# Class token's key and value products taken in plain float32 from unsplit panels, behind the token loop; more buffers and another order of steps at the loop's end

## The chip, the cores and the metric

The kernel runs on the 8 cores of one Trainium2 chip, the same program on each, every core with 4 of the 32 images. The time is the device time in microseconds (us) of the slowest core; less is better. The engines of a core have their own instruction queues and run them in order: PE (TensorE, matmuls; its weight loads are PEld in the profile), DVE (VectorE), ACT (ScalarE), POOL (GpSimd) and SP (SyncE, which here only issues DMAs). They meet through semaphores.

## The reference

```
h = tok(log_dt, Lambda, x)                     # 32 images x 128 tokens x 1024
h = concat([cls_tok, h], axis=1)               # 129 rows: the class token first
n = layernorm(h)
q, k, v = n @ wq.T, n @ wk.T, n @ wv.T         # 32 query heads, 8 key/value heads, size 32
q, k = rope(q), rope(k)
h = h + softmax(causal(q k^T / sqrt(32))) v @ wo.T
h = h + layernorm(h) @ (sum_k alphas_k * bases_k).T
```

`tok` is a state-space kernel: a sum over 64 complex modes of a weight times exp(mode * position), for each of the 128 tokens. All is float32. The class token is the same for all images, and it stands at position 0, where the rotation is the identity. So its normed row, its key (256 numbers) and its value (256 numbers) are each computed once per core. The kernel subtracts the class token's key from every key, and its value from every value; a score then is relative to the class token's score, and the value is added back behind the softmax.

## The kernel before

A float32 product that must be exact is split here: a matrix is kept as a high part (rounded to float32r) and a low part (matrix minus high part), and `three` sums high x high, high x low and low x high. The weights come in 14 panels of 1024 x 256: panel 0 is the value panel, panel 1 the key panel, 2 to 5 the queries, 6 to 9 the output projection, 10 to 13 the last linear layer. A panel lands in one of two buffers (`stage0`, `stage1`), ACT writes its high part, and DVE or POOL its low part; only then may the buffer take the next panel. The high and low parts of panels 0 and 1 are `w0` and `w1`.

**The prelude and its token loop.** Of 16 steps (`STEPS`) each makes 8 tokens of all images. In step i DVE and POOL write four products (L676, L677, L416, L417), DVE adds two of them (L680), PE multiplies (L718), ACT copies the result out of PSUM (L493) to one of `XK` = 3 buffers, and SP stores it to DRAM (L336). PE may write a result when the one two steps earlier is copied out. In between, other work is put behind a fixed step: the four row tiles of 128 tokens (t = 1 to 4; t = 0 is the class token, 32 equal rows) are read back from DRAM, normed and transposed. For t = 0, 1, 2 this happens in the loop: ACT takes sum and squares (L507, L515), POOL the power -1/2 (L404, `p_rstd`), ACT norms (L524), PE transposes (L737), ACT writes the high part (`high_parts`, L487) and DVE the low part (`low_parts`, L663). Tuples as `START`, `TURN_AFTER`, `HIGH_AFTER`, `SPLIT_AFTER`, `ROWS_AFTER` say behind which step a piece stands. The first two read-back tiles lie in `wfs`, the buffers through which the last layer's weights go to DRAM, so their load waits for those stores.

**The end of the loop.** DVE's queue ends with the low part of the key panel (L682, 128 x 2048, both inputs in SBUF; it sets `key_low`) and the low parts of tile 1. POOL's ends with `p_rstd` of tile 2 and the low part of the value panel (L422, 128 x 2048), which waits for `key_low`.

**The transformer.** `schedule()` writes out one list of steps, and each engine walks through it and takes what is its own. Steps named below: `ns`/`n` are statistics and norm of tiles 3 and 4 (called 2 and 3 there; DVE L1177 and L1194, with the power on POOL L1043), `x` their transposes (PE L1352, ACT L1115, DVE L1251), `ck` and `cv` the class token's key and value products (24 matmuls each, through L1318), `ckt` and `cvt` their transposes to a column (PE L1364), `kp` the part of the key product that needs tiles 1 and 2 only (24 matmuls for each of two blocks), `k` the rest of it, `q` the queries, `v` the values. On PE the order is: transposes of tile 2, `ck`, `kp 0`, `x 2`, `kp 1`, `x 3`, `cv`, `ckt`, `cvt`, `k 0`, `k 1`, `q 0`, and on. The key's bank is written by `kp` and finished by `k`.

SP loads panel n of the transformer as soon as panel n - 2's low part is taken (L1009). From `v 0` on the attention of 8 units begins, with the output projection and the last layer put in between; no line of it is touched by the change.

## Time and profile before

| what | us |
| --- | --- |
| median of 3 runs | 319.14 |
| lowest, highest | 318.44, 319.16 |
| profiled execution: span of the slowest core (core 3) | 317.7 |
| spans of the 8 cores | 312.5 to 317.7 |
| PE busy on core 3 | 264.6 (83%) |
| DVE, ACT, POOL busy on core 3 | 206.6, 163.5, 153.3 |

The span runs from a core's first instruction to its last; the time of a run also holds what lies around it, here 319.14 - 317.7 = 1.4 us beside the median. All times of rows are us from the span's start on core 3 unless a core is named. A busy share is an average over stages: up to about 80 us the core is in the token loop, where PE is at work about half of the time, and from about 85 us PE has hardly a gap for 90 us. What matters for the change are the 25 us around that border.

```profile
PE   0076539766599999999998599999999989999996
DVE  0999978799845744376949977896897654321111
ACT  2799906288606040047868768877987624200000
POOL 3478989999810475831596672100010437660000
PEclk9998556799789999999999979999999999999999
```

Each digit is a slice of 7.9 us: tenths of busy time, and in the last row tenths of full speed of PE's granted clock.

### The profile page before, as it was taken

The numbers are of one execution on the slowest core, as the hardware profiler recorded it, in microseconds if no ns is written. First come the engines' busy times: TensorE is split into PE (matmuls) and PEld (weight loads), VectorE is DVE, ScalarE is ACT, GpSimd is POOL, SyncE is SP. The second block draws the span as 40 slices with busy tenths as digits, with TensorE's granted clock in tenths as the row PEclk, the third lists the DMA queues.
The fourth block names the chain that finished last, engine by engine and source line by source line (L and its number), as shares of the span: only waits on it lengthen the run. The fifth ranks groups of instructions, "written<-read, shape, count | busy, mean of one in ns | idle before, by whom it ended". The sixth has DMA issues, their size and how long they took to land.

```text
span 317.7 us, 7669 instructions; the slowest of 8 cores (312.5 to 317.7 us)
## 1 busy us (share of the span) xinstructions
PE 264.6 (83%) x3084; PEld 238.5 (75%) x3084; DVE 206.6 (65%) x373; ACT 163.5 (51%) x446; POOL 153.3 (48%) x127
## 2 busy tenths in 40 slices
PE   0076539766599999999998599999999989999996
PEld 0076528666499988997876378877887879999996
DVE  0999978799845744376949977896897654321111
ACT  2799906288606040047868768877987624200000
POOL 3478989999810475831596672100010437660000
PEclk9998556799789999999999979999999999999999
DMA  5938988774572572303123124000000030511111
GB/s 111 375 133 290 358 270 267 219 246 124 129 244 88 144 274 112 134 0 110 37 120 134 33 100 135 2 2 0 3 3 0 2 132 2 182 38 50 35 50 52
DMA packets 17203, 37.66 MB, mean 119 GB/s; under 512 B 9840, under 2 KB 12432, under 8 KB 13840
## 3 DMA queue, kind: packets, MB, share of 16 engines
q1 hardware_dynamic: 15872, 28.76, 28.5%
q0 software_dynamic: 1152, 8.39, 7.4%
q8 instruction: 25, 0.41, 0.5%
q14 instruction: 10, 0.08, 0.1%
q10 hardware_dynamic: 144, 0.02, 0.0%
HBM read 24.57 MB, written 8.40 MB: 104 GB/s over the span
## 4 chain that ended last, share of the span: by engine, by line
PE 65%; DVE 10%; POOL 9%; ACT 6%; issue 5%; DMA 5%; DVEq 0%; ACTq 0%; POOLq 0%
PE pI L1318 35%; PE pS L1318 16%; PE pT L1423 4%; PE pS L1412 2%; PE pO L1440 2%; DMA logdt<-in_log_dt 2%; POOL work L416 2%; POOL after_queries L1053 2%; DMA wfs<-x_tok 2%; POOL C L385 2%; ACT pr L1139 1%; PE pI L1352 1%; POOL work L417 1%; DMA x_tok<-xk 1%; PE pW L718 1%
## 5 line engine op out<-in xcount | busy, mean ns | idle before, releaser
L1139 ACT ACTIVATE pr<-pr,top 128x128 f32<-128x128 f32 x128 | 49.5, 394 | 22.9 <-DVE top L1264 22.9
L1318 PE MATMUL pI<-w,th 128*128 128x256 f32 x208 | 39.2, 288 | 1.3 <-DVE x L1303 1.2
L698 PE MATMUL pW<-pick,base 128*128 128x32 bf16 x768 | 21.1, 184 | 22.4 <-POOL pick L367 17.6
L698 PEld LDWEIGHTS pW<-pick,base 128*128 128x128 bf16 x768 | 20.5, 102 | 22.9 <-POOL pick L367 17.7
L1303 DVE TENSOR_TENSOR x<-pI,x 128x256 f32<-128x256 f32 x37 | 15.5, 420 | 31.5 <-PE pI L1318 31.5
L718 PE MATMUL pW<-work 128*64 128x64 f32 x512 | 21.2, 243 | 16.4 <-DVE work L680 8.4
L1318 PEld LDWEIGHTS pI<-w,th 128*128 128x128 f32 x208 | 32.3, 191 | 2.5 <-DVE x L1303 1.5
L718 PEld LDWEIGHTS pW<-work 128*64 128x64 f32 x512 | 19.1, 155 | 18.1 <-issue 14.9
L1091 POOL TENSOR_TENSOR rs<-rs,rope 128x512 f32<-128x512 f32 x9 | 15.5, 1721 | 31.1 <-DVE rs L1205 19.2
L1318 PE MATMUL pI<-w,tl 128*128 128x256 f32 x104 | 29.4, 282 | 0.0
L1318 PE MATMUL pI<-wh,th 128*128 128x256 f32 x96 | 28.9, 301 | 0.0
L1151 ACT ACTIVATE pt<-pT 128x512 f32<-128x512 f32 x32 | 18.9, 591 | 19.1 <-PE pT L1423 15.9
L1318 PE MATMUL pI<-wl,th 128*128 128x256 f32 x96 | 27.7, 288 | 0.0
L1318 PE MATMUL pI<-wh,tl 128*128 128x256 f32 x96 | 27.6, 288 | 0.0
L1080 POOL COPY last_tokens<-rec 128x512 f32<-128x512 f32 x8 | 6.8, 854 | 37.2 <-DVE rec L1272 37.2
L1139 ACT ACTIVATION_READ_ACCUMULATOR pr<-pr,top 128x1 f32 x128 | 24.7, 193 | 0.0
L1264 DVE TENSOR_REDUCE top<-pr 128x4 f32<-128x516 f32 x32 | 22.1, 691 | 1.1
L1260 DVE TENSOR_TENSOR pr<-pS,mask 128x512 f32<-128x512 f32 x32 | 21.5, 672 | 2.0 <-PE pS L1412 2.0
L1423 PE MATMUL pT<-ident,pr 128*128 128x128 f32 x128 | 19.7, 276 | 2.9 <-ACT pt L1151 2.7
L1318 PEld LDWEIGHTS pI<-wh,th 128*128 128x128 f32 x96 | 18.9, 197 | 3.7 <-issue 3.7
L1318 PE MATMUL pI<-th,w 128*128 128x512 f32 x64 | 20.8, 396 | 0.0
L1318 PEld LDWEIGHTS pI<-w,tl 128*128 128x128 f32 x104 | 19.9, 191 | 0.0
(245 smaller groups left out, 776.3 us busy)
## 6 DMA issues: line engine op xcount, KB each, us to landing
stage<-in_panels SPq DMA_DIRECT2D x10, 1024.0 KB, 6.2
base<-in_bases POOLq DMA_DIRECT2D x8, 1024.0 KB, 9.6
wf<-wfs SPq DMA_DIRECT2D x4, 1024.0 KB, 6.7
stage<-wf SPq DMA_DIRECT2D x4, 1024.0 KB, 4.9
x<-x_tok SPq DMA_DIRECT2D x4, 512.0 KB, 9.9
out_tokens<-x SPq DMA_DIRECT2D x16, 128.0 KB, 1.8
x_tok<-xk SPq DMA_DIRECT2D x10, 128.0 KB, 4.0
wfs<-x_tok SPq DMA_DIRECT2D x2, 512.0 KB, 4.3
```

The source lines that it names most:

```text
L385: G_.tensor_tensor(t[:], t[:], mpart("C"), ALU.mult).then_inc(scaled, 1)
L698: last = nc.tensor.matmul(pW[n % 2 if n < LATE else 1][:, i, OB * b:OB * (b + 1)], base[n % NBASE][:, b, P * i:P * (i + 1)], pick[:, NPART ...
L718: last = nc.tensor.matmul(pK[i % 2][64 * r:64 * r + NB * NA, q * NBT:(q + 1) * NBT], G[u][:, h * NB * NA:(h + 1) * NB * NA], b[u][:, h * N ...
L1080: nc.gpsimd.tensor_copy(recb.rearrange("p (m j d) -> p m j d", m=4, j=4), rec[u % 2][:].rearrange("p (j m) -> p m j", m=4).unsqueeze(3) .b ...
L1091: nc.gpsimd.tensor_tensor(both(rs[r % 2][:]), both(rs[r % 2][:]), sin, ALU.mult).then_inc(sin_done, 1)
L1139: last = nc.scalar.activation(v, v, ACT.Exp, scale=-1.0, bias=top[par][:, 4 * j + m:4 * j + m + 1], accum_out=sums[par][:, 4 * j + m:4 * j ...
L1151: nc.scalar.activation(pt[j][:], pT[:], ACT.Copy).then_inc(pt_copied, 1)
L1260: V_.tensor_tensor(v, four(pS[j]), mask[:].unsqueeze(1).broadcast_to([P, 4, T]), ALU.add).then_inc(masked, 1)
L1264: V_.tensor_reduce(tops(top[par], j), with_zero(pr[par], j), AX.X, ALU.min).then_inc(top_ready, 1)
L1303: V_.tensor_tensor(res, bank[:, 0:PW], res, ALU.add).then_inc(item_taken, 1)
L1318: last = nc.tensor.matmul(out, lhs(a, i), rhs(b, i), start=(i == blocks.start and k == 0), stop=(i == blocks.stop - 1 and k == 2))
L1423: last = nc.tensor.transpose(pT[:, m * T:(m + 1) * T], pr[u % 2][:, c:c + T], ident[:])
```

## The change

- `ck` and `cv` no longer use the split panels and 24 matmuls. They take the unsplit panel out of `stage`, and the class token's normed column as 32 equal columns (`c32`), in plain float32. Block i of 8 goes to the 32 output rows 32 * (i mod 4), so four column groups hold four partial sums, each in 32 equal rows. `ckt` and `cvt` sum them by a product with `share` (1/32 everywhere); `cvt` also makes the full value row. 8 matmuls each, in banks of their own (`pT`, `pO`). The low part of the class token's column in the loop is gone.
- On PE both products now stand straight behind the transposes of tile 2, then `kp 0`, `ckt`, `cvt`, `kp 1`, all of `x 2` and `x 3`, `k 0`. `k` gets a wait for the low parts of `x 3`.
- DVE's queue: low parts of tile 1 before the key panel's low part, low parts of tile 2 before the statistics. POOL: the value panel's low part no longer waits for `key_low`; two small memsets stand later. SP: a panel's load also waits until the unsplit product has been taken.
- In the loop: four buffers for the results (`XK`), own buffers for the first rows, and other steps for loads, stores, panels and norms.

What stands in the queues at the three places that the prediction speaks of, without the parts that are alike:

DVE, from the last step of the token loop on, before (`pG`, `work` are the loop's; `w<-stage` is the key panel's low part, `tl` the low part of a tile, `BN_STATS` the statistics of a tile):

```order
L680 TENSOR_TENSOR work<-pG,work 128x512 [waits p_g2_ready,p_g1_ready]
L682 TENSOR_TENSOR w<-stage,w 128x2048 [waits split_high]
L663 TENSOR_TENSOR tl<-pW,th 128x16x32 [waits p_high_ready] x2
L1153 UNCONDITIONAL_BRANCH
L1177 BN_STATS stats<-xn 128x6 [waits p_multiplied,rows_loaded0]
```

and now:

```order
L680 TENSOR_TENSOR work<-pG,work 128x512 [waits p_g2_ready,p_g1_ready]
L665 TENSOR_TENSOR tl<-pW,th 128x16x32 [waits p_high_ready] x2
L683 TENSOR_TENSOR w<-stage,w 128x2048 [waits split_high]
L1168 UNCONDITIONAL_BRANCH
L665 TENSOR_TENSOR tl<-pW,th 128x16x32 [waits p_high_ready] x2
L1192 BN_STATS stats<-xn 128x6 [waits p_multiplied,rows_loaded0]
```

Tile 1's low parts moved ahead of the key panel's, tile 2's ahead of the statistics.

POOL, from the last step of the token loop on, before (`w<-stage` is the value panel's low part):

```order
L417 TENSOR_TENSOR work<-U,phase 128x512
L404 TENSOR_TENSOR p_rstd<-p_var,minus_half 128x1 [waits p_var_ready]
L422 TENSOR_TENSOR w<-stage,w 128x2048 [waits p_key_panel_low,split_high]
L1029 UNCONDITIONAL_BRANCH
L1036 MEMSET pr 128x16 [waits tok_stored2,tok_stored1,p_turned,tok_stored0,const_loaded]
```

and now:

```order
L415 TENSOR_TENSOR work<-U,phase 128x512
L402 TENSOR_TENSOR p_rstd<-p_var,minus_half 128x1 [waits p_var_ready]
L419 TENSOR_TENSOR w<-stage,w 128x2048 [waits split_high]
L1043 UNCONDITIONAL_BRANCH
L1052 TENSOR_TENSOR rstd<-mv,minus_half 128x1 [waits var_ready,const_loaded]
```

The wait of the value panel's low part for `p_key_panel_low` is gone.

PE, from the last transposes of the loop to the second `kp`, now (`c` is the column `c32`; `pT` is the value's bank, `pO` the key's; 15 more rows of the first `kp` are left out):

```order
L740 MATMUL pW<-ident,rows 128x128 x3
L1378 MATMUL pT<-stage,c 32x256 [waits panel_loaded0,p_high_ready,const_loaded]
L1378 MATMUL pT<-stage,c 32x256 x7
L1378 MATMUL pO<-stage,c 32x256 [waits panel_loaded1,p_high_ready]
L1378 MATMUL pO<-stage,c 32x256 x7
L1335 MATMUL pS<-th,w 128x4x64 [waits p_evicted,p_low_ready,p_key_panel_low]
...
L1384 MATMUL pO<-share,last_tokens 128x2 [waits share_ready,item_taken]
L1384 MATMUL pT<-share,last_tokens 128x2 [waits share_ready,item_taken]
L1387 MATMUL pT<-last_tokens,share 128x256
L1335 MATMUL pS<-th,w 128x4x64 [waits p_evicted,p_low_ready,p_key_panel_low]
```

Before, `ck` stood there with 24 matmuls, and `x 2`, `x 3` and the 24 of `cv` between the two `kp` and behind them.

The diff, without declarations and renumbered semaphore values:

```diff
@@ -47,3 +47,3 @@
 STEPS = H // HC
-XK = 3
+XK = 4
 QUARTER = STEPS // 4
@@ -110,13 +110,12 @@
     START = (0, 2 * QUARTER - 1, 3 * QUARTER - 1)
-    SQUARE, NORM, RSTD = 1, 2, 5
-    TURN_AFTER = (8, 11, STEPS - 1)
-    HIGH_AFTER = (8, 12, STEPS - 1)
-    LOW_AFTER = 11
+    SQUARE, NORM, RSTD = 1, (2, 2, 3), 5
+    TURN_AFTER = (8, 10, STEPS - 1)
+    HIGH_AFTER = (8, 11, STEPS - 1)
     after = lambda i, lag: [t for t, first in enumerate(START) if min(first + lag, STEPS - 1) == i]
     before = lambda i, lag: [t for t, first in enumerate(START) if min(first + lag, STEPS) == i]
-    PANEL_AFTER = (0, 1)
-    SPLIT_AFTER = (9, 5)
+    PANEL_AFTER = (3, 0)
+    SPLIT_AFTER = (10, 4)
     CHUNK_AFTER = {2: LATE, 5: LATE + 1}
-    STORE_AFTER = {1: 2, 6: 3}
-    ROWS_AFTER = {4: 0, 9: 1, 12: 2}
+    STORE_AFTER = {5: 2, 10: 3}
+    ROWS_AFTER = {4: 0, 8: 1, 12: 2}
     A_QUARTERS = {1: 1, 4: 2, 7: 3}
@@ -182,3 +181,3 @@
 
-        rows = [mem["xn"][0]] + [wfs[t % 2][:].rearrange("p i n -> p (i n)")[:, 0:D] for t in range(2)]
+        rows = [mem["xn"][0]] + [sb(f"rows{t}", [P, D]) for t in range(2)]
         unused = D1a
...
@@ -325,3 +323,2 @@
 
-                    sp.wait_ge(wf_stored[q % 2], 32)
                     load_rows(sp, mem, io, steps, rows[q + 1], rows_loaded[q])
...
@@ -420,6 +418,5 @@
             pool.wait_ge(mem["split_high"], 2)
-            pool.wait_ge(key_low, 1)
             G_.tensor_tensor(mem["w0"][:, 1].rearrange("p i n -> p (i n)"), mem["stage"][0][:],
                              mem["w0"][:, 0].rearrange("p i n -> p (i n)").bitcast(F32),
-                             ALU.subtract).then_inc(mem["split_low"], 2)
+                             ALU.subtract).then_inc(mem["split_low"], 1)
 
@@ -485,2 +482,7 @@
                     act.wait_ge(turned, 2 * t + half + 1)
+                    if t == 0:
+                        nc.scalar.activation(mem["c32"][:, 4 * half:4 * half + 4],
+                                             pX[half][:, 0:4 * CW].rearrange("p (i c) -> p i c", i=4)[:, :, 0],
+                                             ACT.Copy).then_inc(high_ready, 1)
+                        continue
                     high, _, source = tile_parts(t, half)
@@ -518,3 +520,3 @@
                     nc.scalar.activation(var[r], squares[r], ACT.Identity, bias=signs[r, 10:11]).then_inc(var_ready, 1)
-                for t in after(i, NORM):
+                for t in (t for t, first in enumerate(START) if first + NORM[t] == i):
                     r = tile_rows(t)
@@ -665,4 +667,2 @@
             for i in range(STEPS):
-                if i == LOW_AFTER:
-                    low_parts(0)
                 u = i % DEEP
@@ -680,2 +680,3 @@
                 V.tensor_tensor(G[u], pG[:], G2[u], ALU.add).then_inc(g_ready, 1)
+            low_parts(1)
             dve.wait_ge(mem["split_high"], 1)
@@ -684,3 +685,2 @@
                             ALU.subtract).then_inc(key_low, 1)
-            low_parts(1)
             mem["low_of_last_rows"] = lambda: low_parts(2)
@@ -731,3 +731,6 @@
 
-                        need(pe, low_ready, 2 * (t - 1) + half + 1)
+                        if t == 1:
+                            pe.wait_ge(high_ready, half + 1)
+                        elif t == 2:
+                            pe.wait_ge(low_ready, half + 1)
                         r = tile_rows(t)
@@ -771,4 +774,4 @@
     o = lambda b, half, *panels: [("o", p, b, half) for p in panels]
-    s = [("ns", 2), ("n", 2), ("ns", 3), ("ck",), ("kp", 0), ("n", 3)] + x(2) + [("kp", 1)] + x(3) + [("split", 2)]
-    s += [("cv",), ("ckt",), ("cvt",), ("low", 2), ("k", 0), ("split", 3), ("k", 1), ("q", 0), ("low", 3), ("q", 1)]
+    s = [("ns", 2), ("cv",), ("ck",), ("kp", 0), ("n", 2), ("ckt",), ("cvt",), ("kp", 1), ("ns", 3), ("n", 3)] + x(2) + x(3)
+    s += [("split", 2), ("low", 2), ("k", 0), ("split", 3), ("k", 1), ("q", 0), ("low", 3), ("q", 1)]
     s += [("split", 4), ("q", 2), ("low", 4), ("q", 3), ("v", 0), ("v", 1)]
...
@@ -1005,3 +1013,9 @@
 
-                sp.wait_ge(split_low, n - 1)
+                if n == K_PANEL + 2:
+                    sp.wait_ge(mem["key_panel_low"], 1)
+                else:
+                    sp.wait_ge(split_low, max(n - 2, 1))
+                if n - 2 in (V_PANEL, K_PANEL):
+
+                    sp.wait_ge(item_ready, ITEM["cv" if n - 2 == V_PANEL else "ck",] + 1)
                 need(sp, sum_ready, min(n - 2, F_PANEL - 1) - O_PANEL + 1)
@@ -1031,7 +1045,2 @@
             pool.wait_ge(const_loaded, 48)
-            for k in range(XK):
-                pool.wait_ge(mem["tok_stored"][k], 16 * len(range(k, STEPS, XK)))
-            pool.wait_ge(mem["rows_turned"], 6)
-            for t in pr:
-                nc.gpsimd.memset(t[:].rearrange("p (n k) -> p n k", k=TZ)[:, :, T:TZ], 0.0).then_inc(zeros_ready, 1)
             for step in SEQ:
...
@@ -1218,2 +1233,3 @@
 
+            mem["low_of_last_rows"]()
             for step in SEQ:
...
@@ -1279,6 +1293,8 @@
                     if kind in ("cv", "ck"):
-                        dve.wait_ge(mem["tok_stored"][(STEPS - 1) % XK], 16 * len(range((STEPS - 1) % XK, STEPS, XK)))
+                        if kind == "cv":
+
+                            dve.wait_ge(mem["tok_stored"][(STEPS - 1) % XK], 16 * len(range((STEPS - 1) % XK, STEPS, XK)))
                         V_.tensor_copy((vrow if kind == "cv" else krow)[:], bank[:, 0:KVW]).then_inc(item_taken, 1)
                     elif kind in ("cvt", "ckt"):
-                        src = bank[:, 0:2 * P].rearrange("p (k t) -> p k t", k=2)[:, :, 0]
+                        src = bank[:, 0:4].rearrange("p (k t) -> p k t", k=2)[:, :, 0]
                         if kind == "ckt":
@@ -1286,2 +1302,3 @@
                         else:
+                            V_.tensor_copy(vrow[:], bank[:, KVW:2 * KVW])
                             V_.tensor_copy(vcol[:], src).then_inc(item_taken, 1)
@@ -1291,3 +1308,3 @@
                     elif kind == "v":
-                        dve.wait_ge(item_taken, ITEM["cv",] + 1)
+                        dve.wait_ge(item_taken, ITEM["cvt",] + 1)
                         by_head = lambda t: t.rearrange("p (h d) -> p h d", d=HD)
...
@@ -1355,11 +1372,18 @@
 
-                    if kind == "ck":
-                        pe.wait_ge(mem["early_low"], 2)
-                        pe.wait_ge(mem["tokens_evicted"], STEPS)
-                    last = three(bank[:, 0:KVW], lambda k, i: C[k][:, i, 0:1].broadcast_to([P, P]), lambda k, i: W[k][:, i, :])
+                    raw = V_PANEL if kind == "cv" else K_PANEL
+                    pe.wait_ge(mem["class_column_ready"], 2)
+                    pe.wait_ge(panel_loaded[raw], 16)
+                    for i in range(IC):
+                        rows = slice(CW * (i % 4), CW * (i % 4) + CW)
+                        last = nc.tensor.matmul(bank[rows, 0:KVW], mem["c32"][:, i:i + 1].broadcast_to([P, CW]),
+                                                stage[raw][:, PW * i:PW * (i + 1)], start=(i < 4), stop=(i >= 4))
                 elif kind in ("cvt", "ckt"):
-                    pe.wait_ge(item_taken, ITEM[kind[:2],] + 1)
+                    pe.wait_ge(mem["share_ready"], 1)
                     row = vrow if kind == "cvt" else krow
                     for kb in range(2):
-                        last = nc.tensor.transpose(bank[:, P * kb:P * (kb + 1)], row[:, P * kb:P * (kb + 1)], ident[:])
+                        last = nc.tensor.matmul(bank[:, 2 * kb:2 * kb + 2], row[:, P * kb:P * (kb + 1)],
+                                                mem["share"][:].broadcast_to([P, 2]), start=True, stop=True)
+                    if kind == "cvt":
+                        last = nc.tensor.matmul(bank[:, KVW:2 * KVW], mem["share"][:].broadcast_to([P, P]), row[:],
+                                                start=True, stop=True)
                 elif kind == "v":
@@ -1368,2 +1392,3 @@
                 elif kind == "k":
+                    pe.wait_ge(item_taken, ITEM["x", 3, 1] + 1)
                     last = key_part(step[1], KEY_PARTS[1])
@@ -1398,3 +1423,4 @@
                     pe.wait_ge(mem["key_panel_low"], 1)
-                    pe.wait_ge(mem["early_low"], 6)
+                    pe.wait_ge(mem["early_low"], 4)
+                    pe.wait_ge(mem["tokens_evicted"], STEPS)
                     key_part(step[1], KEY_PARTS[0])
...
```

## Rows read from the trace of the kernel before

**Rows 1.** Chain that ended last, in order of time: start us, us, what

```profile
84.68 1.97 PE pW L737 x8
86.65 4.56 PE pI L1318 x24
91.21 2.87 PE pS L1318 x24
94.09 0.87 PE pS L1352 x8
...
98.71 2.75 PE pS L1318 x24
...
102.06 0.41 PE pI L1364 x2
102.46 5.76 PE pS L1318 x48
```

**Rows 2.** Timeline, end of the loop: start, us, engine, line, out<-in, [idle before <-releaser]

```profile
76.66 1.06 ACT L507 ACTIVATE D1a<-wfs 128x1024 f32<-128x1024 f32 x1 [1.27 <-DMA wfs<-x_tok]
...
78.31 1.08 ACT L487 ACTIVATE th<-pW 128x512 fp32r<-128x512 f32 x2
...
79.73 0.69 DVE L680 TENSOR_TENSOR work<-pG,work 128x512 f32<-128x512 f32 x1
...
80.34 2.28 DVE L682 TENSOR_TENSOR w<-stage,w 128x2048 fp32r<-128x2048 f32 x1
80.54 0.29 ACT L518 ACTIVATE p_var<-p_squares,small 128x1 f32<-128x1 f32 x1
...
80.91 2.12 POOL L404 TENSOR_TENSOR p_rstd<-p_var,minus_half 128x1 f32<-128x1 f32 x1 [1.29 <-ACT p_var L518]
...
81.25 1.15 PE L718 MATMUL pW<-work 128*64 128x64 f32 x32 [1.46 <-ACT xk L493]
82.54 1.28 DVE L663 TENSOR_TENSOR tl<-pW,th 128x512 fp32r<-128x512 f32 x2
83.00 4.54 POOL L422 TENSOR_TENSOR w<-stage,w 128x2048 fp32r<-128x2048 f32 x1
...
83.39 1.24 ACT L524 ACTIVATE wfs<-wfs,p_bias,p_rstd 128x1024 f32<-128x1024 f32 x1
```

**Rows 3.** Busy time by window: us, PE (x) PEld DVE ACT POOL, PEclk, DMA share, GB/s

```profile
83.80:90.20 6.40, 5.52 (x26) 5.52 (x27) 3.77 (x8) 2.57 (x5) 4.40 (x4) 0.50 0.29 70
90.40:102.00 11.60, 11.27 (x97) 11.03 (x96) 5.79 (x12) 4.78 (x6) 0.55 (x1) 1.00 0.57 205
```

**Rows 4.** Timeline of PE, column groups and one group

```profile
165.38 1.07 PE L1440 MATMUL pO<-pt,V 128*32 128x512 f32 x8
166.27 1.03 PE L1386 MATMUL pI<-wsum,ctop 128*32 128x256 f32 x4
```

**Rows 5.** Timeline of POOL, then of DVE, at the head of the loop

```profile
38.50 1.26 POOL L392 TENSOR_TENSOR phase<-phase,mag 128x512 f32<-128x512 f32 x1
...
38.75 1.57 DVE L654 TENSOR_TENSOR A<-A,mag 128x512 f32<-128x512 f32 x1 [0.52 <-POOL phase L388]
```

**Rows 6.** Timeline, tile 4's norm and its eviction

```profile
93.50 1.29 DVE L1177 BATCH_NORM_STATS2 stats<-xn 128x6 f32<-128x512 f32 x2 [3.91 <-DMA xn<-x_tok]
...
95.30 0.55 POOL L1043 TENSOR_TENSOR rstd<-mv,minus_half 128x1 f32<-128x1 f32 x1 [6.55 <-DVE mv L1182]
95.89 0.81 DVE L1194 TENSOR_SCALAR xn<-xn,mv,rstd 128x1024 f32<-128x1024 f32 x1 [0.32 <-POOL rstd L1043]
...
98.31 1.09 ACT L1115 ACTIVATE th<-pI 128x512 fp32r<-128x512 f32 x2 [2.66 <-PE pI L1352]
```

**Rows 7.** Spans and clock of cores; windows of core 0

```profile
core 0: 313.6 us, clock 0.946
...
core 3: 317.7 us, clock 0.941
...
82.00:85.30 3.30, 3.30 (x17) 3.21 (x16) 2.79 (x7) 1.20 (x2) 3.30 (x1) 0.50 0.71 171
```

33 lines of the change are left out of this document (21 added, 12 removed).

## The prediction

> **What bounds the kernel now.** I read the chain of waits first, then the timeline of all engines around its weak spot, then windows of PE, then the other cores. The chain is to show that from 84.68 us on PE carries the end: the transposes of tile 2 (1.97), `ck` (4.56), `kp 0` (2.87), `x 2` (0.87), `kp 1` (as long as `kp 0`), `x 3` (as `x 2`), `cv` (2.75), `ckt` and `cvt`, and `k 0` from 102.46 [rows 1]. So what is taken from PE here moves all that follows, if nothing else is late. The timeline is to show what holds the start at 84.68: DVE takes the key panel's low part at 80.34, POOL's power, with `p_var` there at 80.83, lasts 2.12 in place of the 0.55 of the same operation at 95.30, and ACT can norm only at 83.39 [rows 2, 6]. The windows are to show PE's clock: after PE had 1.15 us of work between two gaps it was granted 0.50 (1.2 GHz) from 83.8 to 90.2, and 1.00 (2.4 GHz) after that [rows 2, 3].
>
> **Up to the transposes of tile 2.** The token loop is paced by POOL, whose queue there is unchanged, so its last sum still stands at 79.73 [rows 2]. I expect nothing from the fourth result buffer and the own row buffers: what they free is waited for by ACT and SP, beside that pace. The new transposes of tile 1 stand one step earlier on PE and wait for a norm that POOL's power fixes; they delay one step by about 1.1 us, which the two-step slack of POOL just covers. If that cover fails, POOL loses 0 to 1.1 us; I take 0. ACT: tile 1's high parts (1.08) now stand ahead of tile 2's sum and no longer between it and the squares. The sum begins at 76.66 as before or up to 1 us earlier in its own right, so `p_var` comes between 79.9 and 80.9; I take 80.0, as the high parts' 1.08 are out from between. DVE now starts the two low parts of tile 1 (1.28) at 80.4, and the key panel's low part is in its queue at 81.7. So the power meets no such DVE instruction: 80.0 to 80.6, the norm 80.9 to 82.2 (1.24 as at 83.39), transposes from 82.3 instead of 84.68.
>
> **What takes that back.** POOL goes on at once to the value panel's low part (4.54 in one instruction [rows 2]), since its wait for the key panel is gone. It starts at 80.6, a microsecond ahead of DVE's. What then happens to a DVE instruction with both inputs in SBUF stands at the head of the loop [rows 5]: it was issued at 38.75, 0.25 us behind a POOL instruction that ended at 39.76, and took 1.57, which is 1.01 of standing plus 0.56. The reverse case is the power of 2.12 us. I take it that DVE stands until 80.6 + 4.54 = 85.1. Then 2.28 for the key panel's low part, 87.4, and 1.28 for tile 2's low parts, which are queued behind it: 88.7. `kp 0` waits for both. The Trainium skill (SBUF — State Buffer, "Who interferes with whom") has this as a rule: VectorE with two SBUF inputs and a GpSimd operation that reads SBUF share a port pair, and whoever issues first keeps it for the whole instruction. By that rule, the trace agrees with 1.01 us of standing, and the removed wait costs what I count here; without it `kp 0` could start near 86.
>
> **The two products on PE.** Plain float32 with 256 columns is two instructions per matmul; four of them in one column group took 1.03 us, so one matmul 0.41 to 0.51. Four matmuls of 512 columns in four column groups took 0.9 to 1.07 together [rows 4], a quarter of their serial price. Each product is 8 matmuls of 256 in four groups, the same columns as that row: 1.0 us at 2.4 GHz, 2.0 at 1.2 GHz. From above, if the groups don't overlap, 8 x 0.51 = 4.1; from below 0.9. I take 1.0, the row with four groups. PE: transposes 82.3 to 83.4 (half of 1.97, as the gap ahead of them is only about 0.6 us), `cv` and `ck` to 85.4, then it waits for 88.7. So what is cheap here isn't felt: even 2.0 each ends at 88.3 to 89.
>
> **From `kp 0` to `k 0`.** At 2.4 GHz `kp 0` ends at 88.7 + 2.9 = 91.6. Then `ckt` (two columns, 0.1), `cvt` (0.5 with its 256 columns), `kp 1` 2.9, `x 2` 0.9: 96.0. `x 3` needs tile 4's norm. DVE gets to it late, as its queue now has `kcls` and the value row behind `kp 0`: about 1.5 us after 91.6 the statistics begin, and from there the rows give 1.3 + 0.5 to the power, 0.55, 0.81, with gaps 3.2 from 93.50 to 96.70 [rows 6]: 96.3. The rows themselves have landed: before they came at 93.50 with two panels behind them in the queues, and the last result now is copied out 2 us earlier. `x 3` 96.3 to 97.2. Then the new wait of `k`: ACT's second half 0.55 and DVE's 0.64 (half of 1.28) with the handovers, 1.3 to 1.6 (before, `cv` covered it). `k 0` starts at 98.7 in place of 102.46. Behind `k` on PE is `q 0`, which waits for panel 2's low part: ACT's high part (2048 columns, some 2.2 by its 0.55 for 512) and DVE's 2.28 behind the low parts of `x 3` end some 4 us into the 5.8 of `k`, so it is covered. SP's new waits for `cv` and `ck` (done by 85.4) stand ahead of panel loads that by their other waits go out at 85.1 and 87.4, so they hold nothing up. POOL's memsets are moved behind a power and cost nothing. Behind `k 0` nothing is changed, and I let the shift through in full.
>
> **The clock.** PE stands still from about 85.4 to 88.7. Rows 2 and 3 show a fall to 0.50 after 1.15 us of work in 4.9 us, and it then lasted 6.4 us; in core 0 the low clock lasted 3.3 us [rows 7]. I expect the same fall, so that of the dense stretch from 88.7 some 3.3 to 5.5 us are run at half speed. Half of these are lost: 1.6 to 2.8, I take 2.0. `k 0` starts at 100.6 to 100.7.
>
> **Sum.** 102.46 - 100.7 = 1.8, and up to 0.4 more in the slowest core, as the core that wins or loses the clock changes: I say 2.0. Span 317.7 - 2.0 = 315.7; with the 1.4 us around it 317.1. The profiled span plus 1.4 is the median by construction, so both have one base.
>
> **Rivals.**
>
> *The gap is short or the clock stays* (0.22). If DVE isn't held up, or products at 1.2 GHz fill the gap, `kp 0` starts at 86 to 88.7 with the clock at 1.00: `k 0` at 96.5 to 98.7, 3.8 to 6 us gained, 313 to 315.3. For it: in the loop PE works in pieces of 1.15 us between gaps, and the clock there was kept up to 83.8. Against it: a gap of 3.3 us is longer than either of the two ahead of that fall (1.46 ahead of 81.25, and 2.28 from 82.40 to 84.68). I put it at 314.6.
>
> *No change that can be told* (0.18). The lead of the late cores is lost to waits. Core 0 ended 4.1 us ahead of core 3 with the same program [rows 7], and it ran 3.3 us at the low clock, not 6.4. By my sum such a core gains hardly anything. If the present state of core 3 is what I remove, and the new gap leaves some core with 6.6 us at half speed and a power that came late by 1 us, `k 0` is at 101.7 to 102.5: 318.3 to 319.2.
>
> *Slower* (0.15). The clock doesn't come back before `k 0`. Between `kp 0` and `k 0` there now are short waits of PE where there was one of 0.4: for the class rows at `ckt`, for the norm at `x 3`, for the low parts at `k`. All at half speed `kp` takes 5.1 twice, the transposes 2.0 twice, `cvt` 1.0: `k 0` at 88.7 + 15.2 + 1.5 = 105.4, 3 us late, 322. It decides from 7.5 us of low clock on behind 88.7, as 98.7 + 7.5 / 2 = 102.46. For it: core 3 had 6.4 us of it although PE had hardly a gap behind 84.68 [rows 1, 3]. Against it: in both cores it rose within the first dense matmuls, and `kp 0` is 24 of them in a row.
>
> *My forecast* (0.45): 317.1, own range 315.8 to 318.4.
>
> **How the numbers follow.** A measurement of this kernel can tell about 0.3% (1 us) from no change. Faster by more, that is below 318.2: the forecast but for a tenth (0.41) and the first rival: 0.63. Within: the rest of it, 0.18 and a little of the slower case: 0.22. Slower: 0.15. The range to leave out 2 in 10 takes the first rival down to 313.6 and the slower one up to 319.8.
>
> **What would show it.** In the profile after: POOL's 128x2048 low part starts near 80.6 and DVE's key panel instruction takes about 5.7 us in place of 2.28 (issue to end); if it takes 2.3 from 81.7, the first rival holds. PE idle between the second product and `kp 0`; with four groups overlapping, the two products take about 2 us together, 4 at half clock; above 6, they don't overlap. The granted clock in 86 to 95 us gives the next term. `k 0`'s first matmul should start at 100 to 101, and all that stands behind it should keep its distance to it; if it does not, the shift is given back in the attention, which I have ruled out only because no line there is touched.

## The result, and the profile after

The changed kernel takes 322.31 us (median of 8 runs, 321.4 to 323.21), the kernel before beside it 319.44 (8 runs, 318.44 to 321.28): the ratio is 1.0066, 95% interval 1.0037 to 1.0095. It is slower by 0.7%, where 2 us less was forecast. Executions in which one die of the chip ran at a visibly lower granted clock, and so some per cent longer, are left out of all ratios, medians and means here. The profiled execution's slowest core is now core 4.

The spans of three of the eight cores of the changed kernel, with their mean granted clock:

```profile
core 0: 316.1 us, clock 0.951
...
core 3: 317.9 us, clock 0.946
core 4: 321.3 us, clock 0.936
```

Against [rows 7] core 3, on which the prediction was built, moved by 0.2 us, and core 0 became 2.5 us longer. So all cores have to be read. I cut each core's timeline at four events: the start of the loop's first product on POOL, the end of the loop's last sum on DVE, the first matmul of `kp 0`, the first of `q 0`. The table has the mean of the eight cores of the profiled execution in us, and in the last column the mean span of all cores over all the executions that went into the comparison. That mean is steadier than the slowest core (its standard error is 0.1 to 0.35 us), so it tells single edits apart; the stages of a single profiled execution are less steady, as is said below of the loop. A "PE stop" is idle time of PE behind which the profile shows nobody that PE waited for (`<-issue`).

| kernel | loop | loop's end to `kp 0` | `kp 0` to `q 0` | `q 0` to end | longest PE stop in the loop | mean span |
|---|---|---|---|---|---|---|
| before | 40.74 | 9.03 | 17.05 | 210.05 | 0.94 | 315.3 |
| changed | 42.56 | 8.05 | 18.68 | 209.73 | 3.23 | 318.0 |

(The mean span of before comes from three later comparisons, 315.3 to 315.4; in a fourth it was 314.7.) The loop is 1.8 us longer (3.7 in core 4), the stretch behind it 1.0 shorter, the next 1.6 longer; what lies behind `q 0` kept its length. (Four profiled kernels with the changed kernel's loop, itself among them, have 41.98 to 43.05 us there, 42.55 in the mean; three with the old tables and the rest of the loop as changed have 41.02 to 41.39. So the tables are worth some 1.3 us, and a few tenths between two executions tell nothing.) The chain of waits of core 4 (start us, us, what) names the places:

```profile
58.80 2.50 PE pW L698 x96
62.03 4.51 issue
...
85.11 5.61 DVE w L683
92.02 5.46 PE pS L1335 x24
99.02 2.87 PE pS L1335 x24
102.99 1.80 DVE tl L1265 x3
105.70 5.99 PE pS L1335 x48
```

In [rows 1] this chain was on PE from 84.68 on. Now there is a stop of 4.51 us in the loop in which PE waits for nothing that the profile shows, then DVE's low part of the key panel (5.61), a `kp 0` of 5.46 in place of 2.87, and the new wait ahead of `k 0`.

**The stop in the loop.** Timeline of all engines of core 4, changed kernel (start us, us, engine, line, operation, out<-in, idle before and releaser):

```profile
59.00 0.33 SPq L99 DMA_DIRECT2D rows<-x_tok  x1
...
60.21 0.93 SPq L311 DMA_DIRECT2D wf<-wfs  x1
...
61.23 0.80 PE L718 MATMUL pW<-work 128*64 128x64 f32 x18
...
66.54 2.72 PE L718 MATMUL pW<-work 128*64 128x64 f32 x46 [4.51 <-issue]
...
67.74 1.07 POOL L414 TENSOR_TENSOR work<-C,phase 128x512 f32<-128x512 f32 x1 [3.10 <-PE pW L718]
```

PE stops inside step 6, after 18 of its 32 matmuls, and after 4.51 us goes on in the middle of them. POOL, which paces the loop, has used up its slack of two steps and stands for 3.10 us. All eight cores show this stop, of 1.2 to 5.1 us. The kernel before has a smaller one at another place (PE's timeline of its core 4):

```profile
54.97 0.77 PE L718 MATMUL pW<-work 128*64 128x64 f32 x19 [1.42 <-POOL work L416]
56.61 0.68 PE L718 MATMUL pW<-work 128*64 128x64 f32 x13 [0.88 <-issue]
```

Here PE stops after 19 matmuls of step 5. From there to the 18th of step 6 are 13 + 96 + 18 = 127 matmuls. Each matmul is two instructions, its weight load and itself, so this is one block of some 256 instructions. The DMA view has a queue, q8, that fits such blocks. The first row below is of the changed kernel's page; the others are of its core 4, of the windows 62 to 64, 56 to 58, 58 to 60 and 60 to 62 us (packets, MB, share of 16 engines; KB each, us to landing):

```profile
q8 instruction: 24, 0.39, 0.5%
...
q1 hardware_dynamic: 420, 0.57, 93.0%
q8 instruction: 1, 0.02, 4.1%
...
stage<-in_panels SPq DMA_DIRECT2D x1, 1024.0 KB, 7.4
...
rows<-x_tok SPq DMA_DIRECT2D x1, 512.0 KB, 8.4
...
wf<-wfs SPq DMA_DIRECT2D x1, 1024.0 KB, 10.1
```

24 packets are 0.39 MB, 16 KB each, and the page counts 3074 matmuls and 3074 weight loads on PE, 6148 instructions, 24.0 times 256 (the kernel before has 6168 and 25 packets). In core 4 one packet falls in the quarter of a microsecond from 63.75 on, the one before it at 53.25; in between the DMA engines are at work on the value panel's load, the rows load, and the store. PE goes on 2.65 us behind the start of the packet (63.89 and 66.54). In the other seven cores of the changed kernel that distance is 2.2 to 2.5 us (core 6: 64.69 and 66.91; core 0: 61.33 and 63.51), and 2.4 in cores 4 and 0 of the kernel before (54.19 and 56.61, 55.37 and 57.72). So the reading is: PE has run out of instructions, and the next block stands behind data. That it stands behind the data is inferred from the order of events, and from where the stop goes when the data are moved (below). The Trainium skill (Runtime: NRT & Kernel Launch, "Instruction fetch mechanics") has the blocks of 16 KiB, 256 instructions, and calls the cost of passing a border mostly hidden. The size agrees; the cost does not, with 1.2 to 5.1 us here.

**Tile 1's transposes.** ACT and PE of core 4, changed kernel:

```profile
74.78 1.24 ACT L526 ACTIVATE rows<-rows,p_bias,p_rstd 128x1024 f32<-128x1024 f32 x1
...
76.07 1.09 PE L740 MATMUL pW<-ident,rows 128*128 128x128 f32 x8 [2.01 <-ACT rows L526]
```

Placed a step earlier, they make PE stand 2.01 us for the norm.

**Behind the loop.** The same core:

```profile
83.23 0.69 DVE L680 TENSOR_TENSOR work<-pG,work 128x512 f32<-128x512 f32 x1
...
83.48 0.56 POOL L402 TENSOR_TENSOR p_rstd<-p_var,minus_half 128x1 f32<-128x1 f32 x1 [0.35 <-ACT p_var L520]
83.83 1.28 DVE L665 TENSOR_TENSOR tl<-pW,th 128x512 fp32r<-128x512 f32 x2
83.99 4.58 POOL L419 TENSOR_TENSOR w<-stage,w 128x2048 fp32r<-128x2048 f32 x1
...
85.03 5.68 DVE L683 TENSOR_TENSOR w<-stage,w 128x2048 fp32r<-128x2048 f32 x1
...
85.69 1.09 PE L740 MATMUL pW<-ident,rows 128*128 128x128 f32 x8 [0.36 <-ACT rows L526]
...
86.71 1.07 PE L1378 MATMUL pT<-stage,c 128*32 128x256 f32 x16
87.60 1.05 PE L1378 MATMUL pO<-stage,c 128*32 128x256 f32 x16
...
90.64 1.27 DVE L665 TENSOR_TENSOR tl<-pW,th 128x512 fp32r<-128x512 f32 x2
```

The power meets no DVE instruction with two inputs in on-chip memory and takes 0.56, not 2.12 [rows 2]. POOL's value panel starts 1.0 us ahead of DVE's key panel, and DVE's instruction takes 5.68 us in place of 2.28. In the eight cores it takes 5.54 to 5.68. The two class products take 1.07 and 1.05 us and end at 88.65. Then PE stands for 3.4 us, and the windows of the core show what follows (us, busy of PE, PEld, DVE, ACT, POOL, PEclk, DMA share, GB/s):

```profile
88.80:92.00 3.20, 0.00 (x0) 0.01 (x1) 3.20 (x4) 0.00 (x0) 0.00 (x0) 0.84 0.66 142
92.00:97.50 5.50, 5.48 (x26) 5.50 (x27) 2.96 (x7) 0.00 (x0) 0.55 (x1) 0.50 0.99 387
```

The granted clock falls in the standing and is 0.50 (1.2 GHz) for 5.5 us of dense work. Seven of the eight cores have such a fall, three in the standing and four within 1.1 us behind it; in core 6 the clock stays at 1.00 after the same standing of 3.4 us.

### The profile page after: what moved, and what is told of

It reads as the page before. It is cut to its first block, busy times and chain, and to the rows that moved or that the text cites. A ratio compares the mean times of both kernels' runs of the same rounds, so it can differ in the third digit from the quotient of the medians.

```text
span 321.3 us, 7650 instructions; the slowest of 8 cores (316.1 to 321.3 us)
## 1 busy us (share of the span) xinstructions
PE 264.1 (82%) x3074; PEld 237.3 (74%) x3074; DVE 210.2 (65%) x372; ACT 163.3 (51%) x446; POOL 152.1 (47%) x128
## 4 chain that ended last, share of the span: by engine, by line
PE 63%; DVE 13%; POOL 11%; issue 6%; ACT 4%; DMA 2%; DVEq 0%; ACTq 0%; POOLq 0%
PE pI L1335 33%; PE pS L1335 16%; PE pT L1449 4%; POOL work L414 3%; PE pS L1438 2%; POOL work L415 2%; PE pO L1466 2%; PE pW L718 2%; DMA logdt<-in_log_dt 2%; DVE w L683 2%; POOL after_queries L1068 2%; POOL C L383 1%; ACT pr L1154 1%; DVE work L680 1%; PE pI L1369 1%
## 5 line engine op out<-in xcount | busy, mean ns | idle before, releaser
L718 PE MATMUL pW<-work 128*64 128x64 f32 x512 | 23.3, 263 | 15.7 <-DVE work L680 7.9
L718 PEld LDWEIGHTS pW<-work 128*64 128x64 f32 x512 | 21.6, 176 | 17.1 <-issue 15.9
L414 POOL TENSOR_TENSOR work<-C,phase 128x512 f32<-128x512 f32 x16 | 17.3, 1082 | 5.6 <-PE pW L718 3.6
```

The lines of the kernel that those rows point to most:

```text
L414: G_.tensor_tensor(b_view(B2[i % DEEP]), *b_product(C2, D2, i), ALU.mult).then_inc(b2_ready, 1)
L718: last = nc.tensor.matmul(pK[i % 2][64 * r:64 * r + NB * NA, q * NBT:(q + 1) * NBT], G[u][:, h * NB * NA:(h + 1) * NB * NA], b[u][:, h * N ...
```

## Experiments

Each ratio is against the kernel before on the same chip, in five rounds.

### Where the loop's time went

**a_traffic**: both moved transfers back at step 1.

```diff
-    PANEL_AFTER = (3, 0)
-    STORE_AFTER = {5: 2, 10: 3}
+    PANEL_AFTER = (1, 0)
+    STORE_AFTER = {1: 2, 10: 3}
```

> The changed kernel with the transfers in the token loop put back about where they were: the value panel's load behind step 1 (not 3), the store of the third block of weights behind step 1 (not 5). Theory A, that the loop is longer because these two megabyte transfers now stand beside the rows load and TensorE's next instructions come late behind them: the stop of 1.2 to 5.1 us inside step 6 falls to 1.4 us or less on every core, the loop's length falls from a mean of 42.56 us to about 40.8 (before: 40.74), and the time falls by 1.8 to 2.5 us, to about 320 us, ratio to the kernel before 0.998 to 1.001. Rival B, that the earlier transposes of tile 1 or the fourth token buffer's order make the loop longer: the stop and the 42.5 us stay, ratio stays at 1.007.

Measured: ratio 1.0037 (1.0009 to 1.0066), mean span 316.5, so 1.5 us less. The longest stop fell from 3.23 to 1.45 us and went back to step 5 or to the 96 matmuls ahead of it, but the loop of the profiled execution was 42.27 us: 0.3 less, not 1.8. PE still stands 1.2 to 2.0 us at tile 1's transposes, and POOL now stands for that (1.36 us at 76.11 in core 0). So theory A holds for the stops; of the whole length this one execution says less, as `ac_both` below, with the same loop, has 41.18 us.

**b_turn**: tile 1's transposes and high parts a step later again.

```diff
-    TURN_AFTER = (8, 10, STEPS - 1)
-    HIGH_AFTER = (8, 11, STEPS - 1)
+    TURN_AFTER = (8, 11, STEPS - 1)
+    HIGH_AFTER = (8, 12, STEPS - 1)
```

> The changed kernel with tile 1's transposes and high parts behind steps 11 and 12 again (not 10 and 11). Theory A (transfers make the loop longer): the stop inside step 6 stays at 1.2 to 5.1 us, the loop loses at most 0.5 us (what TensorE and GpSimd idled for at the transposes), ratio 1.005 to 1.007. Rival B (the transposes' place makes the loop longer): the loop falls by 1.5 us or more, ratio 1.002 or less.

Measured: ratio 1.0045 (1.0023 to 1.0068), mean span 316.6, 1.4 us less; the stop in step 6 stayed (2.96 us in the mean of the cores' longest), the wait for the norm is gone. I had given it 0.5 us at most. But the loop of its profiled execution is 42.37 us, only 0.2 less, and the stretch behind it 7.74, 0.3 less. So neither theory held alone, and where the 1.4 us come from isn't shown; on top of `ac_both` the same edit gave only 0.4 (below). That POOL's slack covers each of two losses less well when the other is there would fit, and is argued.

**l_panel** and **m_store**: one transfer back at a time (the first line of a_traffic's diff, then the second).

> The changed kernel with only the value panel's load put back behind step 1 (the store of the third block of weights stays behind step 5). If the panel's megabyte in front of the rows load and of one of TensorE's 16 KB instruction packets is what makes the stop in step 6, the stop falls from a mean of 3.2 us to about 1.4 and moves to another packet, loop about 41.8 us. If it is the store (issued 1.2 us behind the rows load), the stop in step 6 stays at 2 to 5 us and the loop at 42.5. Ratio 1.002 to 1.007 either way; the profile decides.

> The changed kernel with only the store of the third block of weights put back behind step 1 (the value panel's load stays behind step 3). If the panel makes the stop in step 6, it stays at 2 to 5 us; if the store does, it falls to 1.4 us or less. Ratio 1.002 to 1.007 either way; the profile decides.

Measured: l_panel 1.0028 (1.0002 to 1.0055), mean span 316.4, longest stop 0.85 us, loop 41.51 (two cores have no stop). m_store 1.0064 (1.0033 to 1.0094), 317.4, 3.19 and 42.61. The value panel is what makes the stop. PE's timeline of core 6 in l_panel shows a step 6 without one:

```profile
59.64 1.34 PE L718 MATMUL pW<-work 128*64 128x64 f32 x32
62.06 1.15 PE L718 MATMUL pW<-work 128*64 128x64 f32 x32 [1.08 <-POOL work L414]
```

**n_before**: the kernel before with only the transfers moved.

```diff
-    PANEL_AFTER = (0, 1)
-    SPLIT_AFTER = (9, 5)
-    STORE_AFTER = {1: 2, 6: 3}
-    ROWS_AFTER = {4: 0, 9: 1, 12: 2}
+    PANEL_AFTER = (3, 0)
+    SPLIT_AFTER = (10, 4)
+    STORE_AFTER = {5: 2, 10: 3}
+    ROWS_AFTER = {4: 0, 8: 1, 12: 2}
```

(and own buffers for the first rows, without the wait for the stores)

> The kernel before with the changed kernel's transfers alone: value panel behind step 3 and key panel behind step 0, split behind steps 10 and 4, stores behind steps 5 and 10, rows behind step 8, with own buffers for the first rows (without them the rows load would wait for the stores). Transposes, class token and sequence stay as before. Theory: TensorE's stop moves from step 5 to step 6 and grows from a mean of 0.9 us to about 3; the loop grows from 40.7 to about 42 us; ratio 1.003 to 1.007. Rival: without the fourth token buffer and the changed order nothing happens, loop 40.7, ratio 1.000.

Measured: the longest stop moved to step 6 in seven of eight cores and grew from 0.94 to 3.34 us, and the loop from 40.74 to 42.48, as expected. PE of core 6:

```profile
58.40 0.80 PE L717 MATMUL pW<-work 128*64 128x64 f32 x18
64.53 3.78 PE L717 MATMUL pW<-work 128*64 128x64 f32 x65 [5.33 <-issue]
```

But the ratio was 1.0011 (0.9984 to 1.0037), mean span 315.2: no change, where 1.003 to 1.007 was expected. The stretch behind the loop became shorter, 7.71 us in place of 9.03: in four cores it takes 6.7. In windows of 1 us three of these show a granted clock of 1.00 from 80 us on, and the fourth has it back before tile 2's transposes; in the kernel before it falls to 0.50 in all eight, across those transposes and the class products. Why it held in these three cores, after the same wait of 1.54 us ahead of the transposes, isn't settled. So on the kernel before the moved transfers lengthen the loop and cost no time in the end.

**i_loop**: all loop tables as before, the rest as changed (the four lines above reversed, and b_turn's two).

> The changed kernel with the whole loop's tables as before (value panel behind step 0 and key panel behind step 1, stores behind steps 1 and 6, rows behind 4, 9 and 12, splits behind 9 and 5, tile 1 turned behind 11 and 12); four token buffers, own rows buffers, the class token's products and the loop's end stay as changed. Theory A (the tables make the loop longer, by TensorE's late instructions and by tile 1's transposes standing for ScalarE's rows): loop 40.5 to 41.0 us in the mean, TensorE's stop back in step 5 at 1.5 us or less, and from the loop's end on as in the changed kernel (8.0 and 18.7 us); time 1.5 to 2.5 us less than the changed kernel, ratio 0.998 to 1.002. Rival B (the buffers or tile 0's part make it longer): loop stays above 42 us, ratio 1.004 or more.

Measured: ratio 1.0020 (0.9991 to 1.0049), mean span 315.7, 2.3 us less than the changed kernel; loop 41.20 (seven cores 40.5 to 41.7, core 6 43.46 with a stop of 2.70). The fourth token buffer, the own rows buffers and tile 0's part cost nothing that can be seen. It also shows that everything else in the change is worth nothing as it stands: 315.7 against 315.3 before. Core 2 shows the two low parts in the other order, DVE ahead by 0.07 us:

```profile
80.75 2.28 DVE L683 TENSOR_TENSOR w<-stage,w 128x2048 fp32r<-128x2048 f32 x1
80.82 6.67 POOL L419 TENSOR_TENSOR w<-stage,w 128x2048 fp32r<-128x2048 f32 x1
```

Here DVE takes its 2.28 us, and POOL's instruction stands (6.67 in place of 4.57). `kp 0` comes 5.76 us behind the loop's end, against 7.70 to 8.99 in the other seven.

### What takes the gain back behind the loop

**c_poolwait**: POOL waits for DVE's key panel again.

```diff
             pool.wait_ge(mem["split_high"], 2)
+            pool.wait_ge(key_low, 1)
             G_.tensor_tensor(mem["w0"][:, 1]...
```

> The changed kernel with one wait put back: GpSimd takes the low part of the value panel only once VectorE's low part of the key panel is done. Theory: the two lock each other out of on-chip memory, so VectorE's instruction falls from 5.68 us to about 2.3 and starts within 1 us of the loop's end; tile 2's low parts and the first key product of tile 2 come 4 to 5 us behind the loop's end instead of 8.0; the gap on TensorE is 1 us or less and the granted clock falls for a shorter stretch or not at all. The time falls by 3 to 5 us, ratio 0.990 to 0.998. Rival: GpSimd's own chain (value low part 4.6 us, then the power and the norm of tile 3) ends 3 us later and the key product of tile 2 that waits for the value panel or for x of tile 3 takes the gain back: the time falls by under 1 us.

Measured: ratio 0.9937 (0.9913 to 0.9961), mean span 313.6, 4.4 us less than the changed kernel. In its core 4:

```profile
83.86 2.28 DVE L684 TENSOR_TENSOR w<-stage,w 128x2048 fp32r<-128x2048 f32 x1
...
86.28 4.62 POOL L420 TENSOR_TENSOR w<-stage,w 128x2048 fp32r<-128x2048 f32 x1 [3.42 <-DVE w L684]
```

DVE takes 2.28 us again, `kp 0` comes 4.70 behind the loop's end in place of 8.05, and from there to `q 0` it is 17.25 us in five cores, 18.75 in three. POOL's chain, the rival, took nothing back. Of the edits that I put back one at a time, the removed wait was the most costly.

**d_pieces**: the removed wait stays removed, POOL's instruction is cut in four.

```diff
-            G_.tensor_tensor(mem["w0"][:, 1]...)          # 128x2048
+            for k in range(4):
+                G_.tensor_tensor(mem["w0"][:, 1]...[:, c])  # 128x512
```

> The changed kernel, GpSimd's low part of the value panel (one instruction of 4.6 us) cut into four over a quarter of the columns each, with no wait added. Theory A, that an instruction of one of the two engines keeps the other out for its whole length: VectorE gets in after at most one or two pieces, its key panel's low part starts and ends 2 to 3.5 us sooner than 8.0 us behind the loop's end minus tile 2's low parts; the gap to the first key product falls from 8.05 to between 4.7 and 7 us, ratio 0.994 to 1.003. Theory B, that the pieces follow each other without letting VectorE in: VectorE's instruction keeps its 5.7 us, gap 8.0, ratio 1.007.

Measured: ratio 0.9936 (0.9907 to 0.9966), mean span 312.8, better than I had given it. DVE and POOL of core 4:

```profile
82.78 7.11 POOL L421 TENSOR_TENSOR w<-stage,w 128x512 fp32r<-128x512 f32 x4
...
83.95 2.28 DVE L685 TENSOR_TENSOR w<-stage,w 128x2048 fp32r<-128x2048 f32 x1
```

DVE gets in between two pieces and keeps its 2.28 us, and POOL's second piece lasts 3.37 us in place of 1.29; POOL's four take 7.11, which is 4.58 for the one instruction, 2.28 for DVE's, and 0.25. So it is the length of one instruction that shuts the other engine out (theory A), and the work of the two is done one after the other in any case. That is the rule cited in the prediction (the Trainium skill, SBUF — State Buffer, "Who interferes with whom"), and the trace agrees with 5.68, 2.28 and 7.11 us.

**ac_both** and **g_three**: the edits together (transfers and POOL's wait; then tile 1's place too).

> Both edits: the two transfers back at step 1, and GpSimd's value panel behind VectorE's key panel. If the two losses are separate, the gains add: 1.8 to 2.5 us from the loop and 3 to 5 from the loop's end, ratio 0.980 to 0.993, about 314 to 317 us. If either theory is wrong, the result equals that of the other edit alone.

> Three edits together: the two transfers at step 1, tile 1's transposes behind step 11, GpSimd's value panel behind VectorE's key panel. With the wait on ScalarE's rows (2.0 us on TensorE before tile 1's transposes) gone, the loop falls from 41.2 us (two edits) to about 40.7, the rest stays (4.7 from the loop's end to the first key product); ratio 0.985 to 0.988. If tile 1's transposes cost nothing, the same 0.988.

Measured: ac_both 0.9881 (0.9850 to 0.9912), mean span 312.1: 5.9 us less than the changed kernel, the sum of 1.5 and 4.4. g_three 0.9882 (0.9845 to 0.9918), 311.7: another 0.4, which is no more than the noise and less than the 1.4 which the same edit gave alone. Its loop is 41.38 us, where 40.7 was expected; one core had a stop of 5.28 us.

**r_fill**: each class product taken twice, the first result overwritten by an equal one.

```diff
-                    for i in range(IC):
+                    for i in [i for _ in range(2) for i in range(IC)]:
```

> The changed kernel with each of the class token's two products taken twice over (the second time from the start again, so the same result): 2.1 us more work for TensorE just where it stands idle for 3.4 us ahead of the first key product. Theory: the clock falls because TensorE stands still there; with the gap at about 1.3 us it stays at 1.00 or falls for less, so from the first key product to the query product it takes 16.9 to 17.3 us in place of 18.7, the first key product starts no later (8.0 us behind the loop's end), and twice the work makes the kernel 1.4 to 1.8 us faster than the changed one: ratio 1.000 to 1.003. Rival: the clock falls for what came earlier (the loop's short pieces of work) and the fill changes nothing: 18.7 us, ratio 1.0066.

Measured: ratio 1.0034 (1.0004 to 1.0065), mean span 315.6 against 314.7 for before in this comparison, so 0.9 longer than before where the changed kernel is 2.7 longer. PE and the windows of its core 2:

```profile
83.14 1.93 PE L1378 MATMUL pT<-stage,c 128*32 128x256 f32 x32
84.89 1.91 PE L1378 MATMUL pO<-stage,c 128*32 128x256 f32 x32
88.44 0.35 PE L1335 MATMUL pS<-th,w 128*128 128x256 f32 x1 [1.64 <-issue]
```

```profile
86.00:88.00 2.00, 0.80 (x16) 0.23 (x8) 2.00 (x3) 0.00 (x0) 0.00 (x0) 1.00 0.61 188
88.00:90.00 2.00, 1.56 (x13) 1.59 (x14) 1.93 (x6) 0.00 (x0) 0.00 (x0) 1.00 0.93 340
```

Twice the work made the kernel faster, by 1.8 us in the mean span (the intervals of the two ratios, 1.0034 and 1.0066, overlap; the stages show it more clearly). The standing fell to 1.64 us, and the fall of the granted clock around the start of `kp 0`, which seven of the changed kernel's cores have, is gone in all eight. Six cores keep 1.00 up to `q 0` and take 16.9 us from `kp 0` to there; two fall later, in `k`'s wait, and take 18.4, where the changed kernel's seven took 18.4 to 19.7. So the clock fell for TensorE's standing still ahead of `kp 0`. The standing doesn't bring the fall every time: in `after`, `a_traffic`, `b_turn`, `l_panel` and `m_store` 39 cores stand for 3.3 to 3.4 us there, and 3 of them keep 1.00.

**h_seq**, **s_four**: g_three with the class token's transpose steps moved into `k`'s wait; then the products four times over on top.

```diff
-  ("kp", 0), ("n", 2), ("ckt",), ("cvt",), ("kp", 1), ("ns", 3), ("n", 3)] + x(2) + x(3)
+  ("kp", 0), ("n", 2), ("kp", 1), ("ns", 3), ("n", 3)] + x(2) + x(3) + [("ckt",), ("cvt",)]
```

> The three edits, and in the sequence the class token's two transpose steps (ckt, cvt) moved from ahead of tile 2's key product's second half to behind tile 3's transposes, just ahead of the next key product. They are 1.1 us of TensorE that then stand in the 1.66 us for which TensorE waits for VectorE's low parts: the wait falls to about 0.5 us, all before it comes 1.1 us sooner; time 0.8 to 1.3 us less than the three edits alone, on cores whose clock falls in that wait 1.5 us more. Rival: VectorE needs ckt's result (the class token's score column) ahead of tile 2's rotated keys, or its small copies now stand in front of the low parts, and nothing is gained: within 0.3 us of the three edits.

> The version with three edits and the moved transpose steps, each of the class token's products taken four times over: 8.4 us of TensorE in place of 2.1, about the 7.3 us that the products took in the kernel before. Theory: with the lock gone, the products lie on the path, so the 6.3 us show in full (first key product 11.0 us behind the loop's end in place of 4.7), ratio 1.003 to 1.008 in place of 0.987. Rival: they lie beside VectorE's low parts or the next wait takes them up, and under 3 us show: ratio 0.996 or less.

Measured: h_seq 0.9868 (0.9830 to 0.9906), mean span 310.6, 1.1 us less than g_three; from `kp 0` to `q 0` 16.56 in seven cores against 17.24. s_four 1.0005 (0.9969 to 1.0042), 314.8. PE of core 0 in s_four:

```profile
83.56 3.66 PE L1379 MATMUL pT<-stage,c 128*32 128x256 f32 x64
87.03 3.64 PE L1379 MATMUL pO<-stage,c 128*32 128x256 f32 x64
90.60 0.39 PE L1336 MATMUL pS<-th,w 128*128 128x256 f32 x1
```

A product costs 1.07 once and 3.66 four times, so 0.86 more for each round of 8 matmuls: I had multiplied the 1.05. `kp 0` comes 9.44 us behind the loop's end, 4.7 later, and 1.0 us of that is won back in the waits behind it. In the mean span 4.2 us are left (4.8 if each version is set against the kernel before on its own chip), between my two theories (6.3, and under 3). With the products as dear as in core 3 of the kernel before (7.3 us for both, of which `ck` ran at half clock) the mended version is just as fast as the kernel before: the cheap products are worth some 4 to 5 us, but only once DVE isn't shut out, as in the changed kernel a second round of them cost nothing (`r_fill`).

### A version that beats both

**k_best** (i_loop's tables, d_pieces, h_seq's sequence), **t_cand** (i_loop's tables, c_poolwait, h_seq's sequence) and **u_cand** (the changed kernel's tables but for the value panel at step 1 and tile 1 a step later, c_poolwait, h_seq's sequence).

> A version meant to beat both: the changed kernel with the loop's tables as before, GpSimd's value panel cut in four pieces (no wait), and the class token's two transpose steps behind tile 3's transposes. From the pieces 4.7 us from the loop's end to the first key product and 16.9 us from there to the query product, from the moved steps another 0.7 us off; from the tables a loop of 40.5 to 41.2 us. Sum against the three edits with the moved steps: 0 to 0.5 us less; ratio 0.983 to 0.988.

> A version meant to beat both: the loop's tables wholly as before, GpSimd's value panel behind VectorE's key panel, the class token's two transpose steps behind tile 3's transposes. Against the version with only three table edits (panel and store at step 1, tile 1 behind 11): 4.7 and 16.6 us behind the loop's end as there, loop 40.5 to 41.2. Ratio 0.983 to 0.988.

> The same with the changed kernel's tables but for the value panel at step 1 and tile 1 behind step 11 (the store of the third block of weights stays behind step 5). As the store alone made no long stops (mean 0.85 us with it at step 5), loop 40.5 to 41.0, the rest 4.7 and 16.6; ratio 0.982 to 0.987. Rival: the store at step 5 costs what it cost before, then as the version with both moved, 0.987.

Measured:

| version | ratio, 95% interval | median us | mean span |
|---|---|---|---|
| k_best | 0.9883, 0.9854 to 0.9912 | 315.51 | 310.8 |
| t_cand | 0.9852, 0.9811 to 0.9894 | 314.90 | 310.5 |
| u_cand | 0.9869, 0.9815 to 0.9923 | 315.27 | 310.3 |

The three and h_seq can't be told from each other. All are 1.2 to 1.5% faster than the kernel before and some 2% faster than the changed one. k_best takes longer in the first stretch (5.28 in place of 4.70) and less in the second (15.59 in place of 16.7). DVE's instruction lasts 2.33 to 3.15 us there, as it waits for a piece of POOL's; but t_cand, with the same loop tables and no pieces, has 5.41 and 16.08, so the pieces aren't the whole cause. k_best's ratio is just above what was expected of it, the other two are within.

## Why the prediction was wrong

**The loop, wrong, and the first step that failed.** The prediction has the loop paced by POOL, "whose queue there is unchanged, so its last sum still stands at 79.73", and has no term at all for the moved loads and stores. The loop lost 1.8 us in the mean of the cores, 3.7 in the slowest. Moved transfers I had priced only by who waits for their data. Nobody waits for the value panel early, and yet its place cost 1.6 us in the changed kernel, as it delayed a block of PE's instructions. The stop in step 5 of the kernel before was in the trace, and I had not read it. Of tile 1's transposes it says "POOL loses 0 to 1.1 us; I take 0": their standing had been seen (as 1.1 us of delay; it is 2.0), and putting them back gave 1.4 alone and 0.4 in the mended version. What it says of the fourth result buffer and the own row buffers, that nothing comes of them, held (`i_loop`).

**The start of `kp 0`, the second step that failed: the distances right, the base wrong.** The lock was forecast at "about 5.7 us" and took 5.68, the products at 1.0 and took 1.07 and 1.05, the power 0.55 and took 0.56; tile 2's transposes at 1.9 us behind the loop's end stood 1.8 behind it, and `kp 0` at 8.3 stood 8.1 behind. But the gain was counted from core 3, where the kernel before has 10.6 us [rows 1, 2]. In four of its eight cores that stretch is 8.2 us (the power there takes 0.55 us, and the clock is down for 3.4 us, not 6.8), and these gained 0.1 to 0.3. The mean gain was 1.0, not 2.5. The rival "no change" said this of core 0; it should have been counted over all eight cores. With a gain of 1.0 and the 0.8 that the sum gives back behind `kp 0` (17.8 against 17.05), the forecast would have been about zero before any loss.

**From `kp 0` to `q 0`, a term too small.** With 2.0 us for the clock the prediction has 12.0 + 5.8 = 17.8 us; the mean was 18.68, and 19.5 in core 4. The clock's share was right (18.43 to 19.69 against 16.9 without it, so 1.5 to 2.8). The rest was 1.1 us too small: without a fall of the clock it is 16.9, not 15.8. In r_fill's core 2 the class token's two transpose steps take 1.14 us, not 0.6, and `x 3` starts 8.35 us behind `kp 0` (88.44 and 96.79), not 7.6, as the norm of tile 4 stands behind the class rows in DVE's queue.

**The stretch behind `q 0`, right**: 210.05 before and 209.73 after.

**The rival on the slower side** (322, the clock stays down until `k 0`) met the time and not the mechanism: the clock came back after 5.5 us of `kp 0` in core 4, before `kp 1`, and 1.8 of the 3.4 us that were lost were lost in the loop. That its 322 is near the measured 322.31 is luck.

So in the profiled executions: the loop +1.8, the start of `kp 0` -1.0, from there to `q 0` +1.6, behind it -0.3, together 2.1 us. The mean span over all executions changed by 2.7. The stretch ahead of the loop, which no edit touches, was 1.1 us longer in the profiled execution of the changed kernel (39.10 against 37.96); between the profiled executions of all these kernels it lies anywhere from 37.8 to 39.1, so I put the difference down to it, without having shown it.

## What to carry to other kernels

Ahead of moving a big transfer, look at the trace for stops of an engine that end in the middle of a row of equal instructions and wait for nothing shown: in this kernel PE's next block of instructions came late there, and a megabyte of data put ahead of it made the stop longer. A wait that keeps two engines out of each other's way may be worth more than it costs (here 4.4 us): ask of each removed wait what then runs beside what, and cut a long instruction where it must overlap. Count a gain over all cores, not from the slowest one of one execution, which may owe its time to something that the change doesn't touch in the others.

## What I had not expected of the hardware

- PE ran out of instructions in mid-step for 1.2 to 5.1 us (5.33 in one experiment) while the data queue had a share of 93% of the DMA engines (core 4, 62 to 64 us); it went on 2.2 to 2.7 us behind the start of the packet on the instruction queue, in all eight cores of the changed kernel.
- More work made the kernel faster: 1.7 us of extra matmuls in a wait kept the granted clock at 1.00 around the start of `kp 0`, and as far as the next wait, in all eight cores.
- Four POOL instructions of 128x512 and one DVE instruction of 128x2048, all with two inputs in on-chip memory, took 7.11 us together, the sum of their times alone and 0.25 us, and DVE's part was not longer for it (2.28). As one instruction, POOL's made DVE's last 5.68 us when POOL came first, and lasted 6.67 itself when DVE did.
- In column groups of 32 a second round of 8 plain float32 matmuls of 256 columns cost 0.86 us on top of 1.07 for the first.
